# Attention and mixture of experts in one kernel: the router's chain of short vector steps is spread otherwise over three blocks, and the last attention steps' flips take another place

## The diff under test

The router's steps move between places on VectorE: choosing the first expert goes behind block 7's results, the second expert, ranks and sums go to other places of block 8, the weights to its end and block 9. `rank_rows` moves from before `down(8, 1)` to behind it. In the last two attention steps the output product of an earlier group stands between the first two and the last two flips, and ScalarE and VectorE split the first two flips ahead of the mixed result, and the last two ahead of the first expert weight piece. VectorE's wait for all stores of the shared blocks moves from before block 16 to before its results.

```diff
--- before.py
+++ after.py
@@ -771,10 +771,12 @@
             last = ALL_STEPS - 1
             exp(last, 2)
             exp(last, 3)
+            for j in range(2):
+                flip_high(last - 1, j)
             mixed_high(last - 2)
+            for j in range(2, QT):
+                flip_high(last - 1, j)
             first_piece_high(0)
-            for j in range(QT):
-                flip_high(last - 1, j)
             first_piece_high(1)
             act.wait_ge(s_wr, 16)
             copy_high(wr_hi[:, :, :], wr_sb[:, :, :], s_wr_hi)
@@ -1266,11 +1268,13 @@
             dve.sem_inc(s_y, RING2)
             last = ALL_STEPS - 1
             row_inverse(last)
+            for j in range(2):
+                flip_low(last - 1, j)
+            mixed_low(last - 2)
+            for j in range(2, QT):
+                flip_low(last - 1, j)
             x2_stats(TILES - 2)
-            mixed_low(last - 2)
             first_piece_low(0)
-            for j in range(QT):
-                flip_low(last - 1, j)
             apply_x2(TILES - 2)
             first_piece_low(1)
             dve.wait_ge(s_wr_hi, 1)
@@ -1309,6 +1313,7 @@
                         dve.wait_ge(e_stored, n * 16)
                 elif n == ROUTED:
                     dve.wait_ge(s_meta, 16)
+                    dve.wait_ge(e_stored, 16 * ROUTED)
                 for a in range(BT):
                     if kind < 2:
                         nc.vector.tensor_tensor(y[:, a, :], dn[a][:, 0:HID], res[:, a, :], ALU.add
@@ -1316,13 +1321,15 @@
                     else:
                         scaled(BT * (n - ROUTED) + a, a, mine)
 
-            def work(n, parity, kind, fresh, swap, more=True, begin_=None, ranked=None,
+            def work(n, parity, kind, fresh, swap, more=True, begin_=None, between=None, ranked=None,
                      turned=None, middle=None, following=None, last=None):
 
                 split = None if fresh is None and swap is None else highs_before(n)
                 if begin_:
                     begin_()
                 times_up(n, 1)
+                if between:
+                    between()
                 h_low(n, 1)
                 if swap is not None:
                     split += 1
@@ -1433,16 +1440,25 @@
                 work(n, n % 2, n // SECOND, n // SECOND if n % SECOND == 0 else None,
                      1 if n == SECOND - 1 else expert_of(0) if n == ROUTED - 1 else None, **at)
 
+            def ranks_and_sums():
+                take_ranks()
+                sum_few()
+                sum_many()
+                totals()
+
+            def sums_and_limits():
+                lower_sums()
+                limits()
+
+
             special = {1: dict(last=small_integers),
-                       SECOND - 1: dict(turned=sigmoid, middle=choose_first, following=second_best, last=second_mark),
-                       SECOND: dict(begin_=shares, turned=row_weights, middle=take_ranks, following=sum_few,
-                                    last=sum_many),
-                       SECOND + 1: dict(begin_=totals, ranked=count_blocks, turned=lower_sums, middle=limits, following=places,
-                                        last=slots),
+                       SECOND - 1: dict(turned=sigmoid, last=choose_first),
+                       SECOND: dict(between=second_best, turned=second_mark, middle=ranks_and_sums, last=shares),
+                       SECOND + 1: dict(between=row_weights, turned=count_blocks, middle=sums_and_limits,
+                                        following=places, last=slots),
                        SECOND + 2: dict(middle=owners_in_front, last=owners_behind)}
             for n in range(ROUTED):
                 run(n, **special.get(n, {}))
-            dve.wait_ge(e_stored, 16 * ROUTED)
             before_, mine = None, expert_of(0)
             for at in range(BLOCKS):
                 following = expert_of(at + 1) if at + 1 < BLOCKS else None
@@ -1658,18 +1674,22 @@
                 for j in range(keys):
                     mix(m, j)
             s, z = ALL_STEPS - 2, ALL_STEPS - 1
-            for j in range(QT):
+            for j in range(2):
                 flip_tile(s, j)
             project_out(TILES - 1, 0)
+            for j in range(2, QT):
+                flip_tile(s, j)
             for j in range(QT):
                 mix(s, j)
             project_out(TILES - 1, 1)
             pe.wait_ge(s_low, len(TURNED))
             pe.wait_ge(s_tok, len(TOKS))
             turn_rows(0)
-            for j in range(QT):
+            for j in range(2):
                 flip_tile(z, j)
             project_out(TILES - 1, 2)
+            for j in range(2, QT):
+                flip_tile(z, j)
             for j in range(QT):
                 mix(z, j)
             pe.wait_ge(s_xT, 1)
@@ -1710,9 +1730,9 @@
                     pe.wait_ge(s_added_x, TILES)
                 down(n, 0)
                 gate_up(n, parity, 2)
+                down(n, 1)
                 if n == SECOND:
                     rank_rows()
-                down(n, 1)
                 if is_half(n + 1):
                     pe.wait_ge(s_w, split + 1)
                     pe.wait_ge(s_xT, n + 2)
```

## What the kernel has to compute

```python
# x: (4, 512, 256); 16 heads of 128, 4 key/value heads; 8 experts of 640, top 2, and 2 shared experts
x = x + attention(layernorm(x))            # causal softmax attention, RMS norm of q and k, then @ Wo
xt = layernorm(x).reshape(-1, 256)         # 2048 tokens
scores = sigmoid(xt @ w_router.T)
topk_w, topk_i = top_k(scores, 2)
topk_w = topk_w / sum(topk_w)
expert_out = (silu(xt @ wg.T) * (xt @ wu.T)) @ wd.T      # for each expert
out = sum over the two chosen experts of topk_w * expert_out
out = out + the same products with the two shared experts
return x + out
```

## Baseline

| | |
|---|---|
| time, median of 3 runs | 1060.31 us (1060.19 to 1060.47) |
| the profiled execution | 1060.31 us, span 1058.6 us, mean granted clock 0.991 |
| TensorE busy | 1010.7 us, 95% of the span |
| VectorE, ScalarE, GpSimd busy | 751.6, 663.5, 400.3 us |
| last attention steps, 592 to 608 us | TensorE busy 12.69 of 16 us, granted clock 0.89 |
| 608 to 624 us | TensorE busy 14.94 of 16 us, granted clock 1.00 |
| turns of the block's rows, from block 7 on | at 711.68, 724.05, 741.69, 754.10 and 766.51 us |
| TensorE's waits for VectorE's h_lo, 704 to 780 us | 3.1 us in four |
| TensorE's waits for VectorE's h_lo, 785 to 880 us | 1.1 us in one |

### One profiled run, no edit

The page is one execution under the profiler, slowest core; times in us unless marked ns, Lnnn a source line. Parts: engine busy times, 40 slices in busy tenths (PEclk is TensorE's granted clock), DMA queues, the critical chain, the costliest instruction groups (busy, mean ns, idle before and its releaser), DMA issues.

```text
span 1058.6 us, 19590 instructions
## 1 busy us (share of the span) xinstructions
PE 1010.7 (95%) x6990; PEld 929.4 (88%) x6990; DVE 751.6 (71%) x2115; ACT 663.5 (63%) x1415; POOL 400.3 (38%) x484
## 2 busy tenths in 40 slices
PE   7999999999999999999999899998999999999995
PEld 5789878888878898888888799997999999999985
DVE  5887866787767787667878654437745778878895
ACT  6877667777767777677777542334334566566683
POOL 4555454455453544545454400000370132232232
PEclk9999999999999999999999999999999999999998
DMA  9500000000000000000002116664574132232221
GB/s 296 134 1 16 2 15 17 16 1 16 15 2 16 15 17 1 16 16 8 9 11 71 46 31 225 227 228 161 182 264 86 41 57 45 41 57 45 36 46 20
DMA packets 51376, 67.44 MB, mean 64 GB/s; under 512 B 9168, under 2 KB 47056, under 8 KB 50128
## 3 DMA queue, kind: packets, MB, share of 16 engines
q1 hardware_dynamic: 44128, 56.74, 16.8%
q0 software_dynamic: 7152, 9.46, 5.6%
HBM read 42.79 MB, written 23.40 MB: 63 GB/s over the span
## 4 chain that ended last, share of the span: by engine, by line
PE 70%; issue 10%; DVE 9%; ACT 5%; POOL 4%; DMA 0%; POOLq 0%; DVEq 0%; ACTq 0%
PE scores L1462 6%; PE shared L1462 5%; PE scores L1464 5%; PE scores L1463 5%; PE shared L1464 5%; PE shared L1463 5%; PE flip L1549 5%; PE summed L1462 4%; PE summed L1463 4%; PE summed L1464 4%; PE mixed L1462 4%; PE mixed L1463 3%; PE mixed L1464 3%; PE flip L1464 3%; PE flip L1462 3%
## 5 line engine op out<-in xcount | busy, mean ns | idle before, releaser
L544 POOL TENSOR_TENSOR probs<-probs,rinv 128x256 f32<-128x256 f32 (+3 forms) x252 | 179.2, 742 | 175.3 <-DVE rinv L1010 175.3
L986 DVE CUSTOM_DVE_ANT_0 probs<-scores,mask 128x256 f32<-128x256 f32 (+3 forms) x252 | 119.1, 490 | 73.1 <-issue 73.1
L677 ACT ACTIVATE probs<-probs,nbias,rq 128x256 f32<-128x256 f32 (+3 forms) x252 | 163.9, 652 | 0.2 <-DVE nbias L1003 0.2
L612 POOL DMA_INDIRECT out<-y,meta x39 | 66.0, 1693 | 189.4 <-DVE y L1300 182.0
L904 DVE TENSOR_TENSOR pT_lo<-flip,pT_hi 128x512 fp32r<-128x512 f32 x160 | 103.9, 682 | 20.2 <-ACT pT_hi L683 20.1
L521 POOL TENSOR_TENSOR rq<-ssq,power 128x4 f32<-128x4 f32 x80 | 82.4, 1030 | 93.8 <-DVE ssq L995 93.8
L904 DVE TENSOR_TENSOR ew_lo<-resident,ew_hi 128x1024 fp32r<-128x1024 f32 (+3 forms) x114 | 113.5, 997 | 1.2 <-ACT ew_hi L691 1.0
L683 ACT ACTIVATE pT_hi<-flip 128x512 fp32r<-128x512 f32 x160 | 88.9, 596 | 21.8 <-PE flip L1549 21.4
L691 ACT ACTIVATE ew_hi<-resident 128x1024 fp32r (+6 forms) x114 | 97.7, 872 | 4.7 <-PE shared L1464 2.6
L691 ACT ACTIVATE h_hi<-h 128x512 fp32r<-128x512 f32 (+1 forms) x96 | 53.6, 559 | 69.6 <-DVE h L1037 69.6
L1549 PE MATMUL flip<-ident,probs 128*128 128x128 f32 x636 | 87.8, 276 | 8.8 <-POOL probs L544 4.9
(11 more groups left out here) (248 smaller groups left out, 3357.5 us busy)
## 6 DMA issues: line engine op xcount, KB each, us to landing
resident<-experts SPq DMA_DIRECT2D x9, 1920.0 KB, 8.1
slots_dram<-rows_out SPq DMA_DIRECT2D x2, 2120.0 KB, 19.1
xb<-x2n_dram SPq DMA_DIRECT2D x16, 256.0 KB, 7.1
out<-y SPq DMA_DIRECT2D x16, 256.0 KB, 2.2
xb<-slots_dram SPq DMA_DIRECT2D x16, 256.0 KB, 3.2
x_tok<-x SPq DMA_DIRECT2D x16, 128.0 KB, 2.2
probs<-Wq SPq DMA_DIRECT2D x8, 256.0 KB, 5.4
x_dram<-rows_out SPq DMA_DIRECT2D x16, 128.0 KB, 1.7
```

The costliest lines, as they stand in the source:

```text
L544: pool.tensor_tensor(row, row, scale, ALU.mult).then_inc(s_probs, 1)
L612: pool.indirect_dma_start(out=out, out_offset=bass.IndirectOffsetOnAxis(ap=meta[:, r, EXPERTS:META].bitcast(mybir.dt.int32), axis=0), in_= ...
L677: nc.scalar.activation(row, row, ACT.Exp, bias=nbias[:, u, h:h + 1], scale=rq[:, s % KV, h:h + 1], accum_out=rowsum[:, u, h:h + 1]).then_i ...
L986: nc.vector.tensor_tensor_reduce(out=probs_of(s, h), in0=scores[p % 2][:, 0:n_keys], in1=mask[:, SEQ - n_keys:SEQ], scale=1.0, scalar=-3.0 ...
```

## Forecast, written ahead of the run

TensorE was taken to set the pace where the change acts; 5.5 (router) + 3 (end of attention) + 0.7 (store wait) = 9.2 us off 1060.3 gave 1051.1 us, range 1048.0 to 1055.5.

## Timing with the edit

The kernel after takes 1048.16 us (median of 4 runs, 1046.63 to 1050.12), the kernel before beside it 1060.39 us (1060.19 to 1061.37). The profiled execution took 1046.63 us, with a span of 1044.8 us and a mean granted clock of 0.995. Executions of one kernel lie up to 3.7 us apart here (17 of the kernel before on another chip: 1057.20 to 1060.91 us), so parts of 1 to 2 us are read from the traces, as distances between the turns of the blocks' rows.

A forecast was written before the change was run, and what follows sets the result against it.

The forecast's parts named there:

- That TensorE sets the pace, and what is saved stays saved: Where the change acts TensorE sets the pace; everything behind is bound by it or shifts with it, so the sum stays.
- The router: Blocks 7 to 9: about 4.5 us off between the turns of blocks 8 and 9, about 1 us more; 5.5 together.
- the 6.4 us above the pace: Turn of block 8 to turn of block 9: 17.6 us, against some 11.2 us for a block without router products.
- two small waits of 0.6 and 0.5 us: At down(8, 1) and the count products: h_lo may come 0.6 us late and the marks 0.5 us late.
- No new wait: Block 9: the long sums in front of h end about when their input is needed, so no new wait expected.
- The end of attention: Last attention steps: project_out fills TensorE's 2.62 us wait for the flips' split, and again before the last step; together 3 us.
- The store wait: Block 16: the store wait that moves behind its first products gives perhaps 0.7 us.
- The other side, 1063 us: Twelve steps ahead of block 9's h run late, TensorE waits there and for counts, clock falls twice; chance of slower 0.03.

## Review

### Why the forecast was right in direction and short by a quarter

**Main cause.** The kernel became faster because TensorE, which sets the end, stood idle or at a slow clock for other engines in four stretches, and the change filled or removed nearly all of it. The largest is the router: with only the router's steps moved and the two products that count tokens put behind `down(8, 1)`, the kernel took 1052.3 us where the kernel before took 1058.8, and the traces show 6.1 us less in blocks 8 to 10. With the end of attention alone it took 1054.7 us (4.85 us by the trace), with the store wait alone 1058.5 us (1.5 us by the trace). The three ratios, 0.9936, 0.9960 and 0.9989, multiply to 0.9885; the whole change measured 0.9893 (0.9876 to 0.9909). The parts add up within the interval.

**That TensorE sets the pace, and what is saved stays saved: right.** Each block has one turn, the four transposes of the next block's rows, and the distance from one turn to the next is the time of a block. Between the full blocks, outside the four stretches, these distances are the same before and after to 0.02 us, and 12.45 us taken out of the four appear at the end.

**The router, forecast at 5.5 us (4.5 and 1): 4.93 and 1.17, 6.1 together.** The forecast took 4.5 of the 6.4 us above the pace of an undisturbed block, and 1 us in the next block. The wait of 1.99 us for `h_lo` (the low part of the product `h`) went whole, since block 7's results now stand in front of the choosing of the first expert. In place of the wait of 2.01 us in front of the count products, two small waits of 0.6 and 0.5 us were forecast. They are printed as 0.36 and 0.19 us, and from start to start they are 0.51 and 0.35 more than the usual 0.12. So the printed waits fell from 4.00 to 0.55 us; the other 1.5 us of the 4.93 are about what the slow clock, now gone, cost there. In the kernel before, what ended the wait of 2.01 us was not the count, which VectorE had at 727.67 us, but `xT_lo`, the low part of the turned rows, which ended at 731.61 behind other VectorE work. No new wait arose in front of block 9: its `h_lo` ended at 730.66 us, and its down products started at 731.04, the usual 0.35 behind the turn. What had looked like the risk, twelve dependent steps in a row ahead of block 9's `h`, lay in a stretch in which TensorE had queued products. Both halves of the move matter: with the steps moved on VectorE and the count products left ahead of `down(8, 1)`, TensorE waited 2.23 us for the second expert's mark and the stretch was 14.14 us instead of 12.70; with only the count products moved it was 15.27.

**The end of attention, forecast at 3 us: 4.86. This is the term that was mis-sized most.** The forecast let the output product fill the wait of 2.62 us and a second one before the last step, and that was sized rightly: 2.62 and 0.98 us went and one of 0.50 came, 3.1 us in all. It put the slow clock behind the first wait at nothing: the 4.1 us that follow ran at a mean granted clock of 0.58. (In the slow stretch behind the count products, products start 0.21 to 0.22 us apart in place of 0.12.) One run of a kernel unchanged there kept the clock at 1.00 behind the same wait, and took 28.10 us for the stretch instead of 29.50, so the clock is 1.4 us of the 4.86. With only TensorE's order changed the wait fell to 1.20 us and the stretch to 25.35 us, 4.15 less; moving the splits ahead of the weight piece as well gave the last 0.7 us. So the output product in the gap does most of it, as forecast. What the moved splits give alone was not run; by the rows an estimated 1.7 us, or some 3 if the clock stays. The Trainium skill, in "TensorE: Matmul & The Clock Gate", section "What's actually happening", describes a gate that passes half or all of the clock by how busy TensorE has been of late, and says that the moment of the change varies from run to run. The traces agree: behind that wait the mean over 4.1 us was 0.58 to 0.63 in four kernels and 1.00 in a fifth with the same instructions there. A fall of the clock belongs in a sum with a chance.

**The store wait, forecast at 0.7 us: 1.5.** TensorE's wait is shown as 1.07 us, but from start to start the gap is 1.35 us where 0.12 is usual. With the restart behind it, and a second short pause at the next group of products (0.37 us from start to start, 0.19 with the store wait moved), the distance between turns was 12.87 us against 11.38. The idle time that the profile prints is less than what a wait costs in a stream of short products, since a product is drawn 0.28 us long while the next starts 0.12 us behind it. The printed wait of 0.42 us at 758.33 us in the kernel before is 0.70 from start to start, so 0.58 lost. That block took 12.25 us where the next takes 11.23 (its end is the turn at 766.35 us, not 766.51 as in the table of the kernel before); 0.35 us more of it lie behind its turn, where no wait is printed, and 0.10 in the restart. The forecast had taken less than the printed wait; the distance between two like points would have given the right size.

**The other side, 1063 us, did not come.** It needed VectorE to run late at block 9's `h`, ahead of which twelve dependent steps now stand, and the clock to fall; neither happened, in this kernel or with the router's part alone.

**Sum.** Forecast 5.5 + 3 + 0.7 = 9.2 us; by the traces 6.1 + 4.86 + 1.49 = 12.45 us. All three terms were too small, for two reasons: slow clock left out at the end of attention, and waits priced at or under their printed length. The forecast of 1051.1 us was therefore 2.9 us high, and its lower bound of 1048.0 held by 0.2 us, with two of the four executions below it. The 12.45 us are the difference of two executions, and that of the kernel before had both falls of the clock; by the ratio of the times it is 11.3.

### What to carry to other kernels

When side work must ride on an engine that feeds the one that sets the end, put each piece behind the last instruction that the next products wait for, and put the products that need the side work's result behind products that don't; doing just one of the two left 1.4 to 3.7 us of 6.1 on the table here. Price a wait by the distance between two like points in a disturbed and an undisturbed round, not by the printed idle time, check which gaps make up that distance, and look at the granted clock in the four microseconds behind it. Where TensorE waits for a two-step split, look first for independent products to place in the gap: here they gave 4.15 us, and the earlier split 0.7 on top of them (alone it was not run; the estimate is 1.7 to 3).

### What the runs showed of the hardware that was not expected

- **The same wait does not always cost the clock.** Behind the identical wait of 2.62 us the mean granted clock of the next 4.1 us was 0.58, 0.58, 0.63 and 0.62 in four profiled executions and 1.00 in a fifth. Two waits of 1.99 and 2.01 us, some 5 us apart, were followed by 0.59 to 0.62 in all four kernels that have both; one of 2.23 us by itself, and a pair of 1.99 and 1.11, by 1.00. A fall cost 1.4 us at the end of attention (29.50 less 28.10) and about 1.5 in block 8 (2.37 us saved where the waits shrank by 0.90). It may make up the 3 us by which runs of the kernel before differ: those of 1057.2 to 1058.0 us have a mean granted clock of 0.993 or 0.994 and those above 1060 one of 0.990 or 0.991, but which falls each had is not shown. The spread of the kernel after, which has none of these falls in its profiled execution, stays open.
- **Short VectorE steps cost by their number.** A router step of two operands on 128 elements a partition took 0.29 us and one on 16 elements 0.17 to 0.18 us, against 0.69 us for 512 elements. The Trainium skill, in "VectorE: DVE Perf Modes", section "The TRN2 errata — SBUF-src ops pay a fixed extra latency per instruction", has the fp32 `tensor_tensor` addition take (N + 151) / 0.96 ns; that gives 0.29, 0.17 and 0.69 us, and the trace agrees at all three sizes, for products and comparisons as well.
- **The wait for a store ended well behind its landing.** The last shared block's store was issued at 821.26 us and by the profile landed 2.1 us later, at about 823.4; VectorE, which waited for it, went on at 825.06, 3.8 us behind the issue and 1.7 behind the landing. With the router's part alone it went on 3.46 us behind the issue (814.50 and 817.96).
